# A graph network kernel: split normalised-table store ahead of the edge keys, counts shared by two engines, ten final chunk products inside the hidden stage, root term in the 128-row output product, fault branch inverted

## What was changed

- Prologue: VectorE forms the edge keys after the normalised table instead of before it. The table is written by two instructions, each half is stored on its own. GpSimd gathers the key rows after one group of row gathers instead of two. Of the seven counts of tiles below a threshold, ScalarE makes five and VectorE two.
- Last chunk products: the twelve chunks are taken from the last to the first. Two are done before the fault is tested; the other ten stand in the dense path, two at its start and two in each unit.
- Root term: ScalarE copies the transposed hidden rows under the second aggregation's sums, 96 + 32 = 128 rows, and one product with W2_l three times and W2_r below gives both terms. The separate W2_r product and its addition are gone. As the output is multiplied by 1/count, the hidden values are multiplied by the count before they are transposed, in one more VectorE operation per unit. Each output chunk has a buffer of its own.
- Fault: the dense path is the branch written first in TensorE's and VectorE's programs, the general one the second.

```diff
@@ -54,7 +54,8 @@
     PAD_TILES = [max(0, min(TPG, GROUPS * TPG - (U - 1 - u) * TPG - -(-E // SUB))) for u in range(U)]
     XN = N // P
     XREST = N - XN * P
-    KEYS_AFTER = 2
+    KEYS_AFTER = 1
+    COUNTS_DVE = 2
     XH = (XN + 2) // 2
     ST = U * TPG
...
@@ -216,14 +220,17 @@
         sums_a = arena_coef[0:H3W, 0:NBLK * P]
         src_single = arena_coef[H3W + 15:H3W + 16, 0:PERIODS * P].bitcast(i32)
 
-        sums_st = acc[:, 1, 0:NBUF * 512].rearrange("p (n c) -> p n c", n=NBUF)
-        hid_t = acc[0:HID, 1, NBUF * 512:(NBUF + 2) * 512]
-        hid_at = (NBUF + 2) * 512
-        *hid_c, rest_c = (acc[:, 1, hid_at + n * HIDB * HID:hid_at + (n + 1) * HIDB * HID].rearrange(
-            "p (q c) -> p q c", c=HID) for n in range(3))
-        parts_at = hid_at + 3 * HIDB * HID
-        parts2 = acc[:, 1, parts_at:parts_at + PW].bitcast(bf16)[:, 0:NBLK * H3W].rearrange(
-            "p (b c) -> p b c", c=H3W)
+        hid_c = [acc[:, 1, n * HIDB * HID:(n + 1) * HIDB * HID].rearrange("p (q c) -> p q c", c=HID)
+                 for n in range(3)]
+        parts_at = 3 * HIDB * HID
+        PW2 = NBLK * H3 // 2
+        parts2 = acc[:, 1, parts_at:parts_at + PW2].bitcast(bf16).rearrange("p (b c) -> p b c", c=H3)
+        outs_at = parts_at + PW2
+        outs = [acc[:, 1, outs_at + n * 512:outs_at + (n + 1) * 512] for n in range(6)]
+        edge_flat = edge_rows_f[:, :, :, :].rearrange("p a b e -> p (a b e)")
+        outs += [edge_flat[:, n * 512:(n + 1) * 512] for n in range(6)]
+        outs += [types[:, 0:RESTH * HDST].bitcast(f32)]
+        assert outs_at + 6 * 512 <= ACCW and 6 * 512 <= 2 * BLK * SUB
...
             if q >= PAIRS:
-                return q - PAIRS, SRC_A * PERIODS - 2, 3
+                return FULLC - 1 - (q - PAIRS), SRC_A * PERIODS - 2, 3
             c, g = (j, t - 1) if upper else (t - 1, j)
...
@@ -812,11 +824,14 @@
             act.activation(stat[:, 3, 0:NBLK], stat[:, 2, 0:NBLK], ACT.Sqrt).then_inc(std_ready, 1)
             act.wait_ge(thr_ready, 1)
             act.wait_ge(tile_high_back, 16)
-            for c in range(WC):
-                if c == 3:
-                    act.wait_ge(table_rows_ready, 1)
-                    act.dma_start(tables[0][0:P * XN, :].rearrange("(p j) d -> p j d", p=P),
-                                  xc[:, 0:XN, :]).then_inc(table_stored, 16)
+            by_partition = tables[0][0:P * XN, :].rearrange("(p j) d -> p j d", p=P)
+            for c in range(WC - COUNTS_DVE):
+                if c == 0:
+                    act.wait_ge(table_half_ready, 1)
+                    act.dma_start(by_partition[:, 0:XH, :], xc[:, 0:XH, :]).then_inc(table_stored, 16)
+                if c == 1:
+                    act.wait_ge(table_half_ready, 2)
+                    act.dma_start(by_partition[:, XH:XN, :], xc[:, XH:XN, :]).then_inc(table_stored, 16)
                     act.dma_start(tables[0][P * XN:N, :], xc[0:XREST, XN, :]).then_inc(table_stored, 16)
                 if c:
...
                 act.wait_ge(conv_mm, n)
-                act.activation(sums_st[0:H3W, stage, 0:wide], ps[0:H3W, bank, 0:wide], ACT.Copy).then_inc(conv_read, 1)
-
-            def copy_hidden(e, w):
+                act.activation(outs[f][0:H3, 0:wide], ps[0:H3, bank, 0:wide], ACT.Copy).then_inc(conv_read, 1)
+
+            def copy_hidden(e, blk0, w):
                 act.wait_ge(hid_tr, e + 1)
                 for q in range(0, w, 4):
                     wide = min(w - q, 4) * P
-                    act.activation(hid_t[:, q * P:q * P + wide], ps[0:HID, 5 if q == 0 else NBUF, 0:wide],
-                                   ACT.Copy).then_inc(hid_t_ready, 1)
+                    act.activation(outs[(blk0 + q) // 4][H3:H3 + HID, 0:wide],
+                                   ps[0:HID, 5 if q == 0 else NBUF, 0:wide], ACT.Copy).then_inc(hid_t_ready, 1)
...
             with act.If(fault < 1):
-                for e, (_, w) in enumerate(UNITS):
-                    copy_hidden(e, w)
+                for h in range(2):
+                    act.wait_ge(a_stored[h], 16 * (STEPS + 1 + h))
+                for e, (blk0, w) in enumerate(UNITS):
+                    copy_hidden(e, blk0, w)
                 for f in range(FULLC + 1):
-                    copy_sums(f + 1, f % NBUF if f < FULLC else NBUF, f % NBUF, 512 if f < FULLC else RESTH * HDST)
+                    copy_sums(f + 1, f % NBUF if f < FULLC else NBUF, f, 512 if f < FULLC else RESTH * HDST)
                     if f == 1:
...
@@ -1078,11 +1095,6 @@
             tr = ps[0:BLK, 6, 0:3 * P].rearrange("b (k n) -> b k n", k=3)
             link(dve.tensor_copy(tiles_t[:, :, :], tr[:, 0:2, :]))
             dve.nop().then_inc(tiles_ready, 1)
-            dve.scalar_tensor_tensor(out=keys_all[:, :, :, 0], in0=dst_rows_f, scalar=float(NBLK), in1=blk_of,
-                                     op0=ALU.mult, op1=ALU.add)
-            link(dve.scalar_tensor_tensor(out=keys_all[:, :, :, 1], in0=blk_of, scalar=-float(P), in1=src_rows_f,
-                                          op0=ALU.mult, op1=ALU.add))
-            dve.nop().then_inc(keys_ready, 1)
 
             for h, js in enumerate(halves):
                 dve.wait_ge(squared, h + 1)
@@ -1092,9 +1104,16 @@
             link(dve.reciprocal(st[:, 1, :], st[:, 3, :]))
             scale = st[:, 1, :].unsqueeze(2).to_broadcast([P, NBLK, D])
             dve.wait_ge(mid_ready, 2)
-            link(dve.scalar_tensor_tensor(out=xc[:, 0:NBLK, :], in0=norm_mid, scalar=0.0, in1=scale,
-                                          op0=ALU.max, op1=ALU.mult))
+            for js in halves:
+                link(dve.scalar_tensor_tensor(out=xc[:, js, :], in0=norm_mid[:, js, :], scalar=0.0,
+                                              in1=scale[:, js, :], op0=ALU.max, op1=ALU.mult))
+                dve.nop().then_inc(table_half_ready, 1)
             dve.nop().then_inc(table_rows_ready, 1)
+            dve.scalar_tensor_tensor(out=keys_all[:, :, :, 0], in0=dst_rows_f, scalar=float(NBLK), in1=blk_of,
+                                     op0=ALU.mult, op1=ALU.add)
+            link(dve.scalar_tensor_tensor(out=keys_all[:, :, :, 1], in0=blk_of, scalar=-float(P), in1=src_rows_f,
+                                          op0=ALU.mult, op1=ALU.add))
+            dve.nop().then_inc(keys_ready, 1)
 
             by_group = tr.rearrange("b k (g t) -> b k g t", t=TPG)
             dve.tensor_reduce(low_high_t[:, 0, :], by_group[:, 0, :, :], axis=AX, op=ALU.min)
@@ -1107,8 +1126,13 @@
             link(dve.tensor_copy(meta_t[:, :, :], low_high_t[:, :, :]))
             dve.nop().then_inc(meta_ready, 1)
 
-            dve.wait_ge(tile_signs, WC)
-            link(dve.tensor_scalar(tile_cnt[:, :], tile_cnt[:, :], 0.5, TALL / 2, ALU.mult, ALU.add))
+            dve.wait_ge(tile_high_back, 16)
+            for c in range(WC - COUNTS_DVE, WC):
+                link(dve.tensor_scalar(arena_cols[:, 0:TALL], tile_high, thr[:, 2, c:c + 1], None, ALU.is_lt, ALU.add,
+                                       accum_out=tile_cnt[:, c:c + 1]))
+            dve.wait_ge(tile_signs, WC - COUNTS_DVE)
+            link(dve.tensor_scalar(tile_cnt[:, 0:WC - COUNTS_DVE], tile_cnt[:, 0:WC - COUNTS_DVE], 0.5, TALL / 2,
+                                   ALU.mult, ALU.add))
             link(dve.tensor_copy(tile_cnt_i[:, :], tile_cnt[:, :]))
             dve.nop().then_inc(tile_cnt_ready, 1)
...
@@ -1475,7 +1499,7 @@
                     add_last(q)
                 dve.wait_ge(parts_ready, STEPS + 3)
                 fault = dve.value_load(fault_i[0:1, 0:1], min_val=0, max_val=1)
-                for q in range(PAIRS, TILES_LAST):
+                for q in range(PAIRS, PAIRS + 2):
                     add_last(q)
                 return fault
...
@@ -1550,31 +1574,28 @@
             def hidden(e, blk0, w, link):
 
                 sums = ps[:, SUM_BANKS[e % 2], 0:w * D].rearrange("p (q c) -> p q c", c=D)
-                hid, rest, rc = hid_c[e % 2][:, 0:w, :], rest_c[:, 0:w, :], recip_cnt[:, blk0:blk0 + w]
-                hi, mid_, lo = (parts2[:, blk0:blk0 + w, a:a + HID] for a in (0, HID + 1, 2 * HID + 1))
+                plain, scaled, rc = hid_c[2][:, 0:w, :], hid_c[e % 2][:, 0:w, :], recip_cnt[:, blk0:blk0 + w]
+                cnt = stat[:, 0, 0:w]
+                hi, mid_, lo = (parts2[:, blk0:blk0 + w, n * HID:(n + 1) * HID] for n in range(3))
+                nodes = xb[:, blk0:blk0 + w, :]
                 dve.wait_ge(sums_mm, e + 1)
-                link(dve.tensor_scalar(rc.unsqueeze(2), sums[:, :, HID:HID + 1], 1.0, None, ALU.max))
+                link(dve.tensor_scalar(cnt.unsqueeze(2), sums[:, :, HID:HID + 1], 1.0, None, ALU.max))
                 dve.sem_inc(recip_begun, 1)
-                link(dve.reciprocal(rc, rc))
-                link(dve.tensor_tensor(hid, sums[:, :, 0:HID], rc.unsqueeze(2).to_broadcast([P, w, HID]), ALU.mult))
```

(143 more changed lines are left out.)

## The program it belongs to

```python
h = jnp.maximum(_layernorm(x), 0.0)
# relational layer: per edge, basis-mixed message of h[src], weighted, summed by dst
coeff = w_comp[etype]
msg_b = jnp.einsum('ei,bio->ebo', h[src], weight)
msg = jnp.einsum('ebo,eb->eo', msg_b, coeff) * edge_norm[:, None]
x = x + jax.nn.relu(jax.ops.segment_sum(msg, dst, N) + bias)

# two mean-aggregating layers
def _sage_conv(x, src, dst, W_l, b_l, W_r):
    agg = jax.ops.segment_sum(x[src], dst, N)
    cnt = jax.ops.segment_sum(jnp.ones(E), dst, N)
    return agg / jnp.maximum(cnt, 1.0)[:, None] @ W_l + b_l + x @ W_r

h = jnp.maximum(_layernorm(x), 0.0)
h1 = jax.nn.relu(_sage_conv(h, src, dst, W1_l, b1, W1_r))
x = x + _sage_conv(h1, src, dst, W2_l, b2, W2_r)
```

## Baseline

| | before |
|---|---|
| time, median of 3 runs | 2255.7 us (2252.98 to 2255.97) |
| the profiled execution | 2256.9 us, span 2255.1 us |
| mean granted TensorE clock | 0.738 of full |
| PE busy | 1485.2 us (66%) |
| DVE busy | 1852.6 us (82%) |
| ACT busy | 967.0 us (43%) |
| POOL busy | 1507.0 us (67%) |
| chain that ended last | POOL 48%, issue 19%, PE 13%, DVE 6%, DMA 6% |

### Profiler output for the unedited kernel

How to read it: one execution, slowest core, us unless ns; L and a number is a source line. 1 busy time by engine, 2 the same in 40 slices (tenths; PEclk the granted TensorE clock), 3 DMA queues, 4 the chain that set the end, 5 groups by cost and what they waited for, 6 DMA issues and landing times.

```text
span 2255.1 us, 60457 instructions
## 1 busy us (share of the span) xinstructions
PE 1485.2 (66%) x11820; PEld 837.0 (37%) x11821; DVE 1852.6 (82%) x7347; ACT 967.0 (43%) x3125; POOL 1507.0 (67%) x1582
## 2 busy tenths in 40 slices
PE   1277665665666656666666656656667667677999
PEld 1133333333333333333333333333333334335765
DVE  7599998988988988988988989979989989985400
ACT  4155454544444444444444445445444444441100
POOL 2777777777777777777777777777777777760000
PEclk7556666766856866866757768768868868878899
DMA  5233332323333334334334325325335435458394
GB/s 180 68 72 79 68 72 62 82 55 69 85 65 79 75 70 89 75 72 97 74 67 103 89 61 108 86 62 125 84 67 123 95 79 111 92 118 200 132 333 150
DMA packets 433108, 218.36 MB, mean 97 GB/s; under 512 B 323851, under 2 KB 381631, under 8 KB 432275
## 3 DMA queue, kind: packets, MB, share of 16 engines
q1 hardware_dynamic: 227695, 120.23, 18.9%
q0 software_dynamic: 49968, 51.73, 12.6%
q10 hardware_dynamic: 154884, 40.14, 8.8%
HBM read 166.40 MB, written 46.30 MB: 94 GB/s over the span
## 4 chain that ended last, share of the span: by engine, by line
POOL 48%; issue 19%; PE 13%; DVE 6%; DMA 6%; SPq 4%; ACT 1%; POOLq 1%; DVEq 1%; ACTq 0%
POOL rows L725 48%; PE ps L1843 6%; DMA rows<-table,idx 5%; PE ps L1652 2%; PE ps L1670 2%; DVE arena_win L1306 2%; DVE arena_win L1294 2%; SPq L579 1%; PE ps L1852 1%; SPq L588 1%; PE ps L1725 1%; PE ps L1873 1%; ACT arena_win L925 1%; POOLq L723 1%; SPq L571 0%
## 5 line engine op out<-in xcount | busy, mean ns | idle before, releaser
L725 POOL DMA_INDIRECT rows<-table,idx x1551 | 1490.0, 961 | 511.7 <-issue 450.1
L1294 DVE TENSOR_SCALAR arena_win<-ps,keys 128x128 bf16<-128x128 f32 x2352 | 796.9, 339 | 124.6 <-PE ps L1652 120.4
L1652 PE MATMUL ps<-arena_win 128*128 128x392 bf16 x2352 | 723.8, 437 | 203.2 <-DVE arena_win L1306 179.6
L922 ACT ACTIVATE edge_rows_f<-ps 128x392 fp8e4<-128x392 f32 x784 | 388.8, 496 | 1044.1 <-PE ps L1652 1022.4
L1306 DVE TENSOR_SCALAR arena_win<-iota_q,key_rel 128x392 bf16<-128x392 f16 x2352 | 767.5, 326 | 0.0
L1670 PE MATMUL ps<-wts,rows 128*64 128x48 f32 x6224 | 349.0, 269 | 393.3 <-DMA rows<-table,idx 353.2
L1670 PEld LDWEIGHTS ps<-wts,rows 128*64 128x64 f32 x6224 | 299.6, 180 | 594.9 <-issue 503.5
L925 ACT ACTIVATE arena_win<-ps,neg_exact 128x392 bf16<-128x392 f32 x784 | 456.9, 583 | 0.0
L1652 PEld LDWEIGHTS ps<-arena_win 128*128 128x128 bf16 x2352 | 218.3, 116 | 459.2 <-issue 166.3
L1202 DVE TENSOR_TENSOR wts<-hot,ps 128x384 f32<-128x384 f32 x392 | 211.7, 540 | 0.0
L1725 PE MATMUL ps<-node_rows_a,arena_rows 128*97 128x512 fp8e4 x542 | 169.6, 442 | 10.3 <-DVE arena_coef L1331 7.4
(11 more groups left out here) (190 smaller groups left out, 919.1 us busy)
## 6 DMA issues: line engine op xcount, KB each, us to landing
a_dram<-edge_rows_f SPq DMA_DIRECT2D x101, 392.0 KB
node_rows_a<-a_dram ACTq DMA_DIRECT2D x124, 256.0 KB
types<-types_dram SPq DMA_DIRECT2D x200, 128.0 KB
rows<-table,idx POOLq DMA_INDIRECT x1551
rows_single<-table SPq DMA_DIRECT2D x1536, 0.2 KB
keys<-keys_dram SPq DMA_DIRECT2D x784, 3.0 KB
arena_cols<-a_dram SPq DMA_DIRECT2D x4, 3136.0 KB, 10.7
acc<-a_dram SPq DMA_DIRECT2D x4, 3136.0 KB, 14.5
```

The source lines that it names most:

```text
L725: pool.indirect_dma_start(rows[:, u, t, :], None, tables[k], bass.IndirectOffsetOnAxis(ap=idx[:, u, t:t + 1].bitcast(u32), axis=0),).then_ ...
L922: act.activation(a_half[:, s // HW, :, (s % HW) * WD:(s % HW + 1) * WD], win.rearrange("p (b d) -> p b d", d=WD), ACT.Copy, saturate=True)
L1294: dve.tensor_scalar(row_hot[:, j, v, :], iota_l, keys[:, 2 * u + j, v, 1:2], None, ALU.is_equal)
L1652: ins = pe.matmul(ps[:, 3 + j, 0:WCOL], row_hot[:, j, v, :], col_hot[:, j, v, :], start=v == 0, stop=v == WVIS - 1)
```

## Measured

Faster: a run takes 1.5% less time than it did.

The changed kernel took 2219.65 us (median of 4, 2217.54 to 2222.02) against 2255.23 us before (median of 4). The ratio is 0.9846, 95% interval 0.983 to 0.9862: 35.6 us faster.

What follows compares the result with a forecast made beforehand. GpSimd's gathers were taken to bound the kernel until about 2019 us, then TensorE the tail. Terms -4 - 12.4 + 8 - 14 - 4 + 1 = -25 gave 2231 us, range 2221 to 2243.

Steps and rivals of the forecast that it cites:

- start of the gathers: Prologue: table store ends 5 us earlier, GpSimd may wait some 1 us for the keys; 4 us gained.
- rest product to first hidden unit: Tail, second split chunk to VectorE's first hidden unit: 15.4 us becomes 3 with two chunks, two sum products, no jump; minus 12.4.
- hidden stage (chunks +8, root -14, clock -4): Tail on TensorE: moved chunks add 8 us, root products leaving save 14, a shorter pause saves 4 through the clock.
- first output product to the end: End of the kernel: the jump now comes at VectorE's end, beside the last store; plus 1 us.
- The ten chunks come back at 0.8 us each, plus 8.: Tail: the ten moved chunks return on TensorE at 0.8 us each, as six matmuls took 1.54; plus 8 us.
- The root products leave, minus 14.: Tail: the root products go, six times 1.99 us at full clock, and some ran at half; minus 14 us.
- The granted clock was 0.59 of full behind the jump; the shorter pause saves 4 us of the half clock.: Tail, 18 us behind the jump: granted clock 0.59 of full; a shorter pause should save 4 of them.
- VectorE's additions and scaling hide behind TensorE.: Tail, each unit: VectorE's two additions (0.70 us each) and scaling should hide behind TensorE's 7 to 8 us.

## Afterwards

### Why the prediction was right in direction and too small in size

The change made the kernel 35.6 us faster, 2255.23 to 2219.65 us (ratio 0.9846, 0.983 to 0.9862); 25 us had been forecast. The main cause is work taken out of the tail, behind the gathers, where TensorE's work stands one piece after the other: 28.8 of the 36.9 us between the profiled spans lie there. The largest part is the separate root products with W2_r, 14.25 us. The ten chunk products moved into the hidden stage give 6.9, as they cost next to nothing there: with them the granted clock was 0.86 and 1.00 in the first two stretches of 12 us, where it had been 0.50 (1.2 of 2.4 GHz). The branch order gives about 5. Some 2.6 us of the tail are not assigned to a part by any experiment. The start gave 6.3 directly.

The sum of the forecast, stage by stage, beside the profiles before and after (us):

| part | forecast | measured |
|---|---|---|
| start of the gathers | -4 | -6.3 |
| gather loop | 0 | -2.3 |
| rest product to first hidden unit | -12.4 | -14.9 |
| hidden stage (chunks +8, root -14, clock -4) | -10 | -13.9 |
| first output product to the end | +1 | +0.4 |

The step with the largest error is the hidden stage: the ten chunks were priced at full cost and the gain in clock was put down to the shorter pause. Step by step:

- **"The start gains 4 us, 5 from the table less 1 for the wait for the keys." Too small.** The first gather came 6.3 us earlier (41.55 instead of 47.83). The second half of the table went out only 3.5 us before the old store (36.28 instead of 39.74), but the first gather followed it by 5.3 us instead of 8.1. The wait for the keys came as forecast, 1.30 us, but it was hardly a loss: in the kernel before GpSimd waited 1.94 us for the first group's product at 103 us, and that wait disappeared. With the prologue's edits alone the kernel was 7.2 us faster (4.7 to 9.7). GpSimd issues a gather every 1.25 us from there to the last, so its start moves everything.
- **The gather loop, for which the forecast had nothing, was 2.3 us shorter.** This is not shown to come from the change: over the eight profiled kernels the loop took 1999.5 to 2006.2 us, and on one chip it was no shorter with the new prologue (2004.0 and 2006.2) than with the old one (2003.2 and 2003.5).
- **"Minus 12.4 us ahead of the first hidden unit: two chunks, two sum products and no jump." The mechanism right, the size 14.9.** The stretch from the rest product to the first hidden unit fell from 19.89 to 4.98. The forecast compared unlike stretches: it counted the old one from the second pair of chunks (2054.07, 15.4 us to the first hidden unit) and the new one, two chunks and all, at 3. From the first chunk it was 17.16 before and 2.25 after. With only the branch order changed the stretch from the rest product was 14.80, and VectorE's idle time ahead of its first operation 0.32 us instead of 5.65: the idle time was the way to the path that was written second. The Trainium skill bears on this on "Runtime: NRT & Kernel Launch", section on instruction fetch mechanics: a taken branch to a target that is not yet fetched breaks the sequential prefetch and stalls. The runs agree on the stall, with 4.1 to 5.7 us of idle time in the four kernels that had the jump and none above 0.4 in the others; that it is a fetch no run here shows. With only the ten chunks put back ahead of the test the stretch was 14.16 instead of 4.98: 9.2 us for them and their additions.
- **"The ten chunks come back at 0.8 us each, plus 8." The step that failed most.** They came back as about 2.3 us: with the chunks ahead of the test the hidden stage took 49.62 us, with them inside 51.95. It was costed as if the clock were the same with and without them. Even together with the 4 us forecast for the clock, plus 4 in all, it is 1.7 too much.
- **"The root products leave, minus 14." Right.** Without the root term the old hidden stage took 51.59 instead of 65.84 us, 14.25 less. As forecast, a small part of this was at half clock: in the rows the first two groups take 0.68 and 3.67 us, the other five 1.99 each. The forecast did not have one more thing in it: the three profiled kernels with root products fall to half clock a second time in the hidden stage, for some 3 to 7 us, and the five without them do not.
- **"The granted clock was 0.59 of full behind the jump; the shorter pause saves 4 us of the half clock." The effect was larger and the cause wrong.** The 0.59 was read over a stretch from 2064 us on, which takes in 5.5 us ahead of the first hidden unit; behind it the clock was 0.50 for 24 us. With the pause gone and nothing else changed, the clock in the first 24 us of the hidden stage was 0.55 and 0.50 and the stage took 65.83 us, as long as before. With the pause put back into the changed kernel the clock was 0.73 and 1.00. What decides it are the products of 512 columns. In all eight profiled kernels the clock falls to 0.50 behind the first sum products, with a pause or without one, and comes back while the first run of at least six 512-column products goes through or right behind it. Before, that run begins at 2090.38 us, 20.9 us behind the first hidden unit, and the clock is down for some 27 us; in the changed kernel it begins at 2047.96, 1.9 us behind the first unit, and the clock is down for some 3 us. With the chunk products ahead of the test and done a second time inside the stage, for nobody's use, the clock was 0.86 and 1.00 instead of 0.68 and 0.61, and the stage took 48.66 against 49.62 us with 30 products more. At the rate of six in 1.54 us these are 7.7 us of work, so the clock gave back about as much (an estimate, as stages of two profiles with the same tail differ by 1.0 us). On "TensorE: Matmul & The Clock Gate", part 1, the Trainium skill writes that "the default state is throttled, and activity releases the throttle"; the runs agree on the two levels and on the release by added work. The busy share in the profile was no guide to it here: TensorE was busy in 12.00 of 12.00 us at 0.50.
- **"VectorE's additions and scaling hide behind TensorE." Not wholly.** In the second 12 us of the changed hidden stage VectorE is busy 10.70 us and TensorE 10.61, with short waits for VectorE's additions. The stage takes 3.3 us more with the chunks' additions in it than with the same products repeated and no additions (51.95 against 48.66). So most of what the chunks still cost is VectorE's part, for which the forecast had nothing.
- **"The jump at VectorE's end, plus 1." Right in kind, 0.4.** From the first output product to the end the kernels with the dense path first took 119.9 to 120.2 us, the others 119.7 to 119.8.

With the chunks ahead of the test the clock of the changed tail was 0.68 and 0.61, in the old tail with the dense path first 0.55 and 0.50. The rows show why it came back sooner: with no root products in between, the first long run of 512-column products begins 15.7 us behind the first hidden unit instead of 20.7. What stays open: whether the width of these products or their type matters (they are fp8 with bf16, the narrow ones f32), and what first makes the clock fall. The experiments did not all run on the same chip, so parts add up by stages of single profiles, each within about 1.5 us, and not by whole times.

### What to carry to other kernels

When work moves from one stage into another, price it at the clock that the receiving stage will then have: look in the table by stage for a stretch where TensorE is busy and the granted clock is half, and put wide products there, which here cost 2.3 us instead of 8. Compare like stretches: start the old and the new one at the same instruction. An idle time without a releaser ahead of a branch's second path is worth as much as it shows (5 us), so write the path that runs first. Where one engine issues without a pause from its first instruction on, a short wait for something new may only replace one that it would have had later.

### What was not expected of the hardware

TensorE ran without a gap at half clock for 12 us (busy 12.00 of 12.00 at 0.50, and at 0.55 the 12 us before), doing transposes and f32 products of 33 to 128 columns with a few wide ones among them, behind a stretch at 1.00 and without the pause at the branch. Adding 30 products of 512 columns to a stage that had 0.68 and 0.61 without them brought it to 0.86 and 1.00 and made it no longer (48.66 against 49.62 us).
